# Preparing the next batch inside the second layer of the current one

### What is the reference?

```python
xn = _layernorm(x, axis=-1)
x = x + _L0_attn_ref(xn, ...) + _L0_ffn_ref(xn, ...)
xn = _layernorm(x, axis=-1)
x = x + _L1_attn_ref(xn, ...) + _L1_ffn_ref(xn, ...)

# _L0_attn_ref: 16 heads of 8, causal softmax attention
q, k = _rope(q, k)
att = jnp.einsum('bhtd,bhsd->bhts', q, k) / math.sqrt(DH)
att = att + mask
w = jax.nn.softmax(att, axis=-1)
y = jnp.einsum('bhts,bhsd->bhtd', w, v)
# _L0_ffn_ref: a small model of its own, two layers of local attention
# (8 heads of 64, window 64) and a gated GELU
# _L1_attn_ref: linear attention with elu+1 features, 16 heads of 8
# _L1_ffn_ref: 8 experts of width 512, the two best for each token
```

### What does the change do?

`norm0` is gone. Its load, norm and turning, and the rotations, splits and restacking that stood at the head of `layer0`, are now steps of `layer1` for the batch after (`plan_coming`, from planned time 28 us on), and stand alone once for the first batch (`first_batch`). The splits run on GpSimd instead of VectorE. `Qs0` and `Ks0` are permanent. `layer1` gets its own `xn`, `xT1` and `KV1` in place of `xs_tok`, `xT` and `hT`, and its scatter is planned later. In the last batch the steps prepare a batch that nobody reads (`x` is lengthened by a copy of its first batch). In `layer0` the planned times are 13 us earlier for the causal units and 3 to 4 us earlier for the local jobs.

```diff
+        Qs0 = sb("Qs0", [128, HG, 2, T], BF16)
+        Ks0 = sb("Ks0", [128, HG, 2, T], BF16)
...
+        def plan_coming(plan, t, free):
+
+            def add(engine, step, k, dt, us, after=(), uses=(), frees=(), landing=0.0):
+                plan.add(engine, step, k, t + dt, us, after, [(u, k) for u in uses], [(u, k) for u in frees], landing)
+
+            for hf in range(2):
+                add("SP", "n_load", hf, 0.1 * hf, 0.4, [free and free(hf)], landing=4.0)
+                add("DVE", "n_moments", hf, 4.0 + hf, 2.0, [("SP", "n_load", hf)])
+                add("POOL", "n_moments", hf, 5.0 + hf, 1.05, [("DVE", "n_moments", hf)])
+                add("DVE", "n_normed", hf, 6.0 + hf, 1.45, [("POOL", "n_moments", hf)])
+                add("PE", "n_turn", hf, 7.0 + hf, 0.5, [("DVE", "n_normed", hf)], uses=("nn",))
+                add("ACT", "n_turn", hf, 8.0 + hf, 1.75, [("PE", "n_turn", hf)], frees=("nn",))
+            for r in range(4):
+                j, at = r // 2, 10.0 + 5.0 * (r // 2) + 0.1 * (r % 2)
+                add("PE", "n_rotate", r, at, 1.75, [("ACT", "n_turn", j)], uses=("ncos", "nsin"))
+                add("DVE", "n_rotate", r, at + 1.0, 2.1, [("PE", "n_rotate", r), j and ("ACT", "n_split", 2 * r - 3)], frees=("ncos", "nsin"))
+                add("ACT", "n_rotate", r, at + 2.0, 0.6, [("DVE", "n_rotate", r), j and ("SP", "n_split", 2 * r - 3)])
+                add("SP", "n_rotate", r, at + 2.5, 0.4, [("ACT", "n_rotate", r)], landing=2.4)
+                for u in (2 * r, 2 * r + 1):
+                    add("POOL", "n_split", u, at + 3.0 + u % 2, 1.05, [("ACT", "n_split", u - 1) if u % 2 else ("ACT", "n_rotate", r)])
+                    add("ACT", "n_split", u, at + 3.5 + u % 2, 0.6, [("POOL", "n_split", u)])
+                    add("SP", "n_split", u, at + 4.0 + u % 2, 0.4, [("ACT", "n_split", u)], landing=2.4)
+            for j in range(2):
+                for n in range(2):
+                    add("SP", "n_stack", 2 * j + n, 40.0 + 20.0 * j + n, 2.3 if n == 0 else 4.5, [("SP", "n_split", 4 * j + 1 + 2 * n)], landing=3.0)
...
+            def stack(r):
+                n, j = COMING_ROTS[r]
+                sp.wait_ge(S(f"n_parts_out{n}_{j}"), 16 * 3)
+                dst = (Qs0, Ks0)[n][:].rearrange("p g c t -> p (g c) t")[:, :, 512 * j:512 * j + 512]
+                for h in range(2):
+                    restack(sp, dst, 64 * h, n, slice(h, H, 2), 512 * j, 512, S("n_stacked"), parts0_dram)
...
-                    return 16.0 + 1.9 * min(m, LAG) + 2.7 * min(max(m - LAG, 0), N_UNITS - LAG) + 2.0 * max(m - N_UNITS, 0)
-
-                JOB_AT = [5.0] + [17.0 + 15.6 * n for n in range(NJ - 1)]
...
+                    return 3.0 + 1.9 * min(m, LAG) + 2.7 * min(max(m - LAG, 0), N_UNITS - LAG) + 2.0 * max(m - N_UNITS, 0)
+
+                JOB_AT = [1.0] + [14.0 + 15.6 * n for n in range(NJ - 1)]
...
-                KV = hT[:, 0:2 * H * (DH + 1)].rearrange("p (a h s) -> p a h s", a=2, h=H)
+                KV = sb("KV1", [128, 2, H, DH + 1], F32, second)
+                xn = sb("xn", [128, NT, D], F32, second)
+                xT1 = sb("xT1", [128, T], F32, second)
+                coming = coming_buffers(second)
...
-                    at.update({("scatter", q): 16.5 + 0.1 * q})
+                    at.update({("scatter", q): 40.0 + 0.4 * q})
...
+                plan_coming(plan2, 28.0, lambda hf: ("DVE", "sum", hf))
                 plan2.run()
...
-        norm0(x_dram[0])
+        first_batch(x_dram[0])
         layer0(None)
-        layer1()
+        layer1(x_dram[1])
         with nc.Fori(0, B - 1) as b:
-            norm0(x_later[b])
             layer0(out_dram[b])
-            layer1()
+            layer1(x_later[b])
         last_tiles(out_dram[B - 1])
```

More of the change, by code:

```diff
@@ L73, in constant_arrays @@
     return c
+@dataclass
+class Coming:
+    rot: object
+    parts: object
+    stats: object
+    mean_var: object
+    var_eps: object
+    rstd: object
 @dataclass
@@ L311, in build @@
         end_phase()
[L313 to L347, removed]
         stats = sb("stats", [128, NT, 6])
@@ L359, in shifted_evac, with restack @@
             return act.activation(hT[64:128, t0 + 1:t0 + 1 + n], PS[64:128, bank, 0:n], ACT.Copy)
-        def restack(eng, dst, row0, n, heads, t0, tn, sem):
+        STACKED = 2 * 2 * (len(RUNS) + sum(width for _, width in RUNS))
+        def restack(eng, dst, row0, n, heads, t0, tn, sem, parts_dram):
             src = parts_dram[n, heads, :, :, t0:t0 + tn]
@@ L509, in tiles_on_sync, with coming_buffers @@
             return {"e_load": load, "e_fetch": fetch, "e_keep": keep, "e_store": store}
[L511 to L533, removed]
-                    act.activation(hT[64:128, 0:1], zero[64:128, :], ACT.Copy)
+        def coming_buffers(where):
+            return Coming(sb("rot0", [128, 2, 3, 512], F32, where), sb("parts0", [128, 2, 3, 512], BF16, where), sb("stats0", [128, NT, 6], F32, where),
+                          sb("mean_var0", [128, NT, 2], F32, where), sb("var_eps0", [128, NT], F32, where), sb("rstd0", [128, NT], F32, where))
@@ new lines, in build, with coming_on_tensor, turn, rotate @@
+        COMING_ROTS = [(n, j) for j in range(2) for n in range(2)]
+        def coming_on_tensor(pe, bank, free_bank):
+            def turn(hf):
+                pe.wait_ge(S("n_normed"), hf + 1)
+                free_bank("nn", hf)
+                for c in range(4):
+                    last = pe.transpose(bank("nn", hf, 128 * c, 128 * c + 128), xs_tok[:, 4 * hf + c, :], ident[:])
+                last.then_inc(S("coming_turned"), 1)
+            def rotate(r):
+                n, j = COMING_ROTS[r]
+                pe.wait_ge(S("n_xT"), j + 1)
+                for k, use in enumerate(("ncos", "nsin")):
+                    free_bank(use, r)
+                    last = pe.matmul(bank(use, r), w_attn0[:, 2 * n + k, :], xT[:, 512 * j:512 * j + 512], start=True, stop=True)
+                last.then_inc(S("n_rot_made"), 1)
+            return {"n_turn": turn, "n_rotate": rotate}
@@ new lines, in coming_on_vector, with moments, normed, rotate @@
+        def coming_on_vector(dve, q, bank):
+            link = chain(dve, S("coming_dve"))
+            def moments(hf):
+                tiles = range(4 * hf, 4 * hf + 4)
+                dve.wait_ge(S(f"n_x_in{hf}"), 16)
+                for i in tiles:
+                    last = dve.bn_stats(q.stats[:, i, :], x_tok[:, i, :])
+                link(last)
+                for i in tiles:
+                    last = dve.bn_aggr(q.mean_var[:, i, :], q.stats[:, i, :])
+                link(last)
+                t = slice(tiles[0], tiles[-1] + 1)
+                dve.tensor_scalar(q.var_eps[:, t], q.mean_var[:, t, 1], 1e-5, None, ALU.add).then_inc(S("n_var"), 1)
+            def normed(hf):
+                dve.wait_ge(S("n_rstd"), hf + 1)
+                for i in range(4 * hf, 4 * hf + 4):
+                    last = dve.tensor_scalar(xs_tok[:, i, :], x_tok[:, i, :], q.mean_var[:, i, 0:1], q.rstd[:, i:i + 1], ALU.subtract, ALU.mult)
+                last.then_inc(S("n_normed"), 1)
+            def rotate(r):
+                n, j = COMING_ROTS[r]
+                t = slice(512 * j, 512 * j + 512)
+                dve.wait_ge(S("n_rot_made"), r + 1)
+                if j:
+                    dve.wait_ge(S(f"n_cast{n}"), 3)
+                dve.tensor_tensor(q.rot[:, n, 0], bank("ncos", r), rope[:, 0, t], ALU.mult)
+                dve.tensor_tensor(q.rot[:, n, 1], bank("nsin", r), rope[:, 1, t], ALU.mult).then_inc(S("n_rot_read"), 1)
+                dve.wait_ge(S("n_rot_read"), r + 1)
+                dve.tensor_tensor(q.rot[:, n, 2], q.rot[:, n, 0], q.rot[:, n, 1], ALU.add).then_inc(S(f"n_rotated{n}"), 1)
+            return {"n_moments": moments, "n_normed": normed, "n_rotate": rotate}
@@ new lines, in coming_on_scalar, with turn, cast @@
+        def coming_on_scalar(act, q, bank, bank_of):
+            def turn(hf):
+                act.wait_ge(S("coming_turned"), hf + 1)
+                act.activation(xT[:, 512 * hf:512 * hf + 512], bank("nn", hf), ACT.Copy)
+                if hf == 0:
+                    act.activation(hT[64:128, 0:1], zero[64:128, :], ACT.Copy)
+                shifted_evac(act, bank_of["nn", hf], hf).then_inc(S("n_xT"), 1)
+            def cast(r, k):
+                n, j = COMING_ROTS[r]
+                if k:
+                    act.wait_ge(S(f"n_split{n}"), 2 * j + k)
+                else:
+                    act.wait_ge(S(f"n_rotated{n}"), j + 1)
+                    if j:
+                        act.wait_ge(S(f"n_parts_out{n}_0"), 16 * 3)
+                act.activation(q.parts[:, n, k, :], q.rot[:, n, (2, 0, 1)[k]], ACT.Copy).then_inc(S(f"n_cast{n}"), 1)
+            return {"n_turn": turn, "n_rotate": lambda r: cast(r, 0), "n_split": lambda u: cast(u // 2, u % 2 + 1)}
@@ new lines, in coming_on_gpsimd, with rstds, split @@
+        def coming_on_gpsimd(pool, q):
```

(108 more changed lines are left out.)

78 lines of the change are left out of this document (16 added, 62 removed).

### What did one profiled run look like?

How to read it: one execution, slowest core, us unless ns; L and a number is a source line. 1 busy time by engine, 2 the same in 40 slices (tenths; PEclk the granted TensorE clock), 3 DMA queues, 4 the chain that set the end, 5 groups by cost and what they waited for, 6 DMA issues and landing times. The chain is left out here.

```text
span 2228.5 us, 48681 instructions
## 1 busy us (share of the span) xinstructions
PE 1742.4 (78%) x18176; PEld 1074.8 (48%) x18176; DVE 1395.9 (63%) x2755; ACT 1152.2 (52%) x1920; POOL 673.6 (30%) x697
## 2 busy tenths in 40 slices
PE   1779889676789898768588989875678899896774
PEld 0445445344555565435355556543446555553464
DVE  2977677275866666557575767646577666663731
ACT  1445545422567776531356777652156677663233
POOL 0444332120432323312223332341143333332202
PEclk9999999777999999977799999997889999997787
DMA  5400000032521211013351112012243111101354
GB/s 202 94 14 9 9 9 2 17 92 60 137 56 42 58 44 41 16 45 94 84 120 48 45 44 57 28 28 73 64 115 97 44 50 51 55 8 42 95 164 148
DMA packets 135003, 139.29 MB, mean 63 GB/s; under 512 B 27209, under 2 KB 118473, under 8 KB 134217
## 3 DMA queue, kind: packets, MB, share of 16 engines
q1 hardware_dynamic: 130656, 127.58, 21.1%
q0 software_dynamic: 4096, 8.40, 1.3%
HBM read 104.91 MB, written 28.90 MB: 60 GB/s over the span
## 5 line engine op out<-in xcount | busy, mean ns | idle before, releaser
L986 DVE TENSOR_REDUCE mx<-PS 128x2 f32<-128x1024 f32 (+3 forms) x384 | 360.1, 951 | 111.9 <-PE PS L794 61.1
L1134 ACT ACTIVATE P<-PS 128x1024 f32<-128x1024 f32 (+3 forms) x384 | 305.9, 812 | 224.3 <-PE PS L819 113.4
L856 PE MATMUL PS<-w_qkv,hT 128*128 128x512 f32 x384 | 204.0, 630 | 5.8 <-DVE rb L1021 4.0
L1258 POOL TENSOR_TENSOR nrm<-nrm,minus_half 128x16 f32<-128x16 f32 x64 | 192.2, 3004 | 5.3
L1247 POOL COPY V_C<-V_A 64x520 f32<-64x520 f32 x56 | 39.0, 696 | 457.2 <-ACT V_A L1163 284.0
L833 PE MATMUL PS<-P,Vst 128*9 128x512 f32 (+3 forms) x1536 | 163.6, 498 | 12.3 <-ACT P L1134 11.6
L815 PE MATMUL PS<-Qs,Ks 51*128 51x512 bf16 (+3 forms) x768 | 130.8, 342 | 36.1 <-DVE mx L986 14.6
L790 PE MATMUL PS<-Ks,Qs 48*128 48x512 bf16 (+3 forms) x768 | 129.8, 334 | 28.1 <-DVE sm L1044 18.3
L1041 DVE TENSOR_REDUCE mxl<-PS 128x4 f32<-128x512 f32 x128 | 82.3, 684 | 98.4 <-PE PS L888 98.3
L1265 POOL TENSOR_TENSOR qk<-ra,nrm 128x1024 f32<-128x1024 f32 x64 | 124.0, 1937 | 56.2 <-DVE ra L1033 35.2
L459 ACT ACTIVATE h_exp<-PS,w_exp 128x128 f32<-128x128 f32 x368 | 104.2, 370 | 57.6 <-PE PS L419 57.1
(11 more groups left out here) (225 smaller groups left out, 4032.2 us busy)
## 6 DMA issues: line engine op xcount, KB each, us to landing
w_exp<-in_w_exp SPq DMA_DIRECT2D x92, 514.0 KB, 3.9
parts_dram<-parts SPq DMA_DIRECT2D x96, 128.0 KB, 2.4
xp<-xpos_dram SPq DMA_DIRECT2D x64, 128.0 KB, 2.4
Ks<-parts_dram SPq DMA_DIRECT2D x192, 32.0 KB
xg<-xg_dram SPq DMA_DIRECT2D x92, 64.0 KB, 3.1
y_dram<-y_exp SPq DMA_DIRECT2D x92, 64.0 KB, 3.6
Qs<-parts_dram SPq DMA_DIRECT2D x48, 96.0 KB
Ks<-parts_dram SPq DMA_DIRECT2D x96, 48.0 KB
```

Of the source, the lines that this page charges most:

```text
L856: pe.matmul(bank(use, n), hT[:, 128 * i:128 * i + 128], w_qkv[:, l, INNER * third:INNER * third + INNER], start=True, stop=True).then_inc( ...
L986: dve.reduce_max(mx[:, G % 2, 2 * p:2 * p + 2, i % 4, lo // 512], two_banks(("ma", "mb"), m, hi - lo), AX.X).then_inc(S("max_read"), 1)
L1134: act.activation(P[:, n % NP, :, 0:hi - lo], two_banks(("ka", "kb"), n, hi - lo), ACT.Exp, scale=1.0 / math.sqrt(DH)).then_inc(S("exp"), 1)
L1258: pool.tensor_tensor(flat, flat, minus_half[:, 0:2 * LH], ALU.pow).then_inc(S("nrm"), 1)
```

### How fast was the old version?

| | us |
|---|---|
| time before, median of 3 runs | 2244.64 (2241.16 to 2245.38) |
| the profiled execution's own time | 2230.23 |
| its span in the profile | 2228.5 |
| TensorE (PE) busy | 1742.4 (78%) |
| VectorE (DVE) busy | 1395.9 (63%) |
| ScalarE (ACT) busy | 1152.2 (52%) |
| GpSimd (POOL) busy | 673.6 (30%) |

### Did it help?

The kernel now needs 2.7% more time.

The kernel after takes 2308.39 us (median, 2305.96 to 2310.26), the kernel before 2245.01 us in the same comparison. The ratio is 1.0273, with a 95% interval of 1.0234 to 1.0311: slower, by about 63 us.

What follows compares the result with a forecast made beforehand. The prediction took TensorE to bound the first layer, and VectorE, then TensorE, to be busiest in the second layer's halves. Its terms: 2244.6 - 48 - 48 + 27 + 36 = 2211.6 us, range 2180 to 2238 us.

Steps and rivals of the forecast that it cites:

- The norm phase: Between the layers, ahead of batches two to four: removing it saves 16 of its 22.60 us each, 48 us in all.
- The first layer gains 12 us: First layer, four batches: idle time, moved matmuls and some of the tail give 12 us each, 48 us in all.
- a part of the tail: End of the first layer, where the causal chain ends it: some of this counted within the 12 us gain, not sized separately.
- The rotations' eight matmuls: Head of the first layer: eight matmuls move out, four taking 1.88 us, about 4 us in all.
- The second layer grows by 9 us: Four second layers: about 15 us VectorE and 6 us TensorE work added, of which 9 us each show, 36 us.
- 26 us idle: Second layer: TensorE's idle time, 26 us, counted as room for the moved work.
- Waits in the queues: Second layer: in-order queues, with the half that TensorE fills, let some moved work show, within the 9 us each.
- The first batch's preparation, alone: Ahead of the first batch: preparation runs alone with its restacking exposed, adding about 27 of 33 us.
- The way to slower: Moved work stalls second layer's in-order queues 25 us each, first layer gains only 4: about 2308 us; chance of slower 0.08.

### Why was the prediction wrong?

The kernel was forecast to become faster, at 2211 us, and became slower, at 2308.39 against 2245.01 us. **The main cause: the rotations and the restacking of the causal queries and keys cost 3 to 8 us at the head of the first layer in batches two to four, where they ran beside other work, and 16 to 20 us in the second layer, where most of their time shows; and for the first batch they now stand alone, at 44 us.** Both prices are measured. With this work left out of the second layer, the third stretch from a second layer to the next first layer fell from 117.9 to 97.6 us, and the kernel from 2308.39 to 2226.17 us. With it gone from the first layer and that layer's planned times as before, the layer took 422.1 to 422.9 us in batches two to four where it had taken 425.9 to 430.5. These are single profiled executions, so the lower end, 3 us in a layer, is near what chance gives; 16 to 20 us is far above it. Two steps of the forecast failed for it: the first layer's gain and the second layer's growth, each by 42 us.

Step by step:

- **The norm phase, 16 us each for three batches, 48 us in all: about right.** The gap between the second layer's last instruction and the next first layer's first one fell from 17.3, 22.5 and 22.6 us to 1.7, 9.0 and 8.4, by 43 us together. Not all of it is gain, as the norm's work now stands in the second layer. What is left in the later gaps is in part the landing of the last restacking: with the rotations left out they are about 5.5 us. The norm and turning inside the second layer cost little: with them alone that layer grew by 2 to 6 us, and the third stretch took 97.6 us where before, with a phase of its own, it was 112.5.
- **The first layer gains 12 us, 48 us in four batches: wrong.** It gained 12.0 and 3.7 us in two batches and lost 3.9 and 5.6 us in the others, 6 us in all. The causal maxima did start 22 to 26 us earlier, at 7 to 12 us of the layer instead of at 33. But TensorE had been busy for 27.88 of the first 33.30 us of the fourth, so a chain that starts earlier mostly takes the same engine's turns from the local attention; the measured worth of the head, 3 to 8 us, fits that. The forecast saw this and still took idle time and a part of the tail for gain. It fits too that, across the first two batches of the kernel before, the layer's length goes with TensorE's busy time: the expert tiles add 43.0 us of it (326.84 to 369.79) and 42.8 us of length (387.7 to 430.5). Two things then ate what the head was worth. The new planned times cost 2 to 5 us in batches two to four, by the two runs without rotations in the second layer (426.8, 425.8 and 425.1 us with the new, 422.1, 422.9 and 422.9 with the old; in the first batch they gained 3.9 us). And with the rotations in the second layer the first layers of batches three and four took 5.1 and 6.5 us more than without them there, with the same planned times; that of the second batch took the same 426.8 us. Most of this is lost in the layer's first 11.5 us. In the fourth batch TensorE ran 29 instructions there at a mean clock of 0.58, with a hole of 1.67 us between its seventh and eighth, and without the rotations 58 at 0.87; the first causal scores came 11.1 us after the layer's start, and without the rotations 5.9. These starts lie behind gaps of 8.4 and 5.5 us. What caused the hole stays open.

```profile
1671.60:1683.10 11.50, 8.25 (x29) 5.34 (x30) 1.29 (x3) 3.27 (x6) 0.00 (x0) 0.58 0.44 131
1611.00:1622.50 11.50, 11.50 (x58) 7.18 (x58) 6.39 (x11) 5.49 (x9) 3.30 (x6) 0.87 0.51 148
```

- **The rotations' eight matmuls, 4 us: mis-sized.** The forecast took a timeline row of four instructions in 1.88 us for four of them. The trace has two instructions to a float32 matmul, so the row is one rotation of two matmuls, and four rotations are 7.5 us of TensorE. The count of before says so: 64 such instructions in four batches of eight matmuls.
- **The second layer grows by 9 us, 36 us in four: wrong, by half.** It grew by 17 to 21 us each time, 78 us in four. In the third, all of it is in the second half, which went from 45.6 to 65.2 us. TensorE is busy there for 12.1 us more, where the forecast added 6, and that half had no room for it: TensorE was already busy for 40.19 of 45.6 us. The "26 us idle" of TensorE that the forecast counted on lay almost all in the first half, where VectorE sets the pace and where the next batch's steps don't stand. Planned there, they made the first half 5.7 us longer and the second 9.6 us shorter, and the kernel took 2292.22 us: the place is a part of the cost, the work itself the larger one.
- **Waits in the queues:** one was found, ScalarE held for 4.64 us by a write to DRAM, with TensorE behind it. Freed of it by a second buffer, the third second layer's engines ended 5.7 us earlier and the time stayed at 2305.77 us; the next phase began 15.3 us later, behind the last of the restacking's transfers.
- **The first batch's preparation, alone, 27 us: mis-sized.** It is 43.9 us, give or take a few: in four other runs with this preparation unchanged the first layer started at 91.2 to 96.9 us, here at 93.0. The forecast took the time from the head of a first layer, up to the first maximum, for which by the code only the first group of heads had to be restacked; now all groups must have landed before the layer begins. Rotation, split, write and restacking follow each other: 36.7 us from the first rotation to the last issue, with TensorE busy for 9.74 of them, and 8.5 us more until the transfers have landed and the barrier is past.

```profile
47.80:84.50 36.70, 9.74 (x16) 3.89 (x16) 9.15 (x12) 8.88 (x15) 9.23 (x8) 0.67 0.50 109
84.50:93.00 8.50, 0.00 (x1) 0.03 (x1) 0.00 (x0) 0.03 (x1) 0.04 (x1) 0.50 0.39 88
```

- **The way to slower** that the forecast named, stalls of 25 us in each second layer and a gain of only 4 us in each first one, gave 2308 us. Its kind was right: 19.6 and 1.5 us on average. That its sum hits the measured time is luck, as its stalls were 22 us too long in all and its first batch 17 us too short. Getting slower had been given 8 chances in 100, though the row that spoke for it, TensorE busy for 37.11 of 42.50 us in the fourth second layer's second half, was known.

### What carries over to other kernels?

Work that fills another chain's waits costs little where it is; before it is moved, price it in both places, by the busy share of the engine that sets the pace in each half of the new stage and not by the idle time of the whole stage. An earlier start of one of two chains that share a busy engine isn't by itself a gain: 22 to 26 us of it gave 12.0 us in the first batch, 3.7 in the second and nothing in the others. Preparing the next batch inside the current one also pays ahead of the first batch and behind the last, here 44 and 23 us against four batches. The norm alone was worth moving: with only load, norm and turning in the second layer the stretch to the next first layer was 11 to 15 us shorter than before. A kernel that moves these and leaves the rotations at the head of the first layer was not run; from these stretches (10.6, 13.4 and 14.9 us gained, 4.4 lost in the last) an estimate is about 35 us faster than before.

### What did the runs show of the hardware?

The value projection at the start of the first layer now runs on a slow TensorE. In the kernel after, TensorE's queue stood still for 35.46 us before the first batch's first layer, and the granted clock was 0.50 in the last 8.5 us of it; before the fourth batch's it stood still for 10.28 us. The projection's instructions took 420 ns in the middle. In the kernel before, with the rotations ahead of it, the same matmuls took 272 to 275 ns:

```profile
L776 PE MATMUL PS<-w_attn,xT x64: 272/275/275, 54.6 to 1638.2; 128*128 128x128 f32 x64
```

```profile
L901 PE MATMUL PS<-w_attn,xT x64: 420/421/582, 93.0 to 1678.6; 128*128 128x128 f32 x64
```

The mean granted clock of 0.58 in the first 11.5 us of the fourth first layer is near the lower of the two levels, 1.2 GHz. The Trainium skill, in "TensorE: Matmul & The Clock Gate", section "Part 1: The HAM clock gate", says that the throttled state is the default and that activity releases it; the trace agrees, with 420 ns behind an idle stretch and 275 ns behind busy work. The loss on these rows is small: 16 a batch, about 0.15 us more each, 2.3 us. Most of it isn't new: before, the first rotations paid it, with 5.96 us for the first eight instructions of the fourth first layer where a later four took 1.88.

```profile
1625.46 5.96 PE L769 MATMUL PS<-xT,w_attn 128*128 128x512 f32 x8 [4.28 <-PEq L248]
...
1635.72 1.88 PE L769 MATMUL PS<-xT,w_attn 128*128 128x512 f32 x4
```

The clock column can't be relied on for the first 50 us of these traces: it reads 1.00 there, also while TensorE does nothing, yet in the kernel before the eight turning instructions at 43.14 us took 2.27 us, as those at 1618.92 us did at a clock of 0.50.

A float32 matmul of 512 columns shows as two instructions in the trace, with a median of 592 ns each, which is easily read as two matmuls.
